# Masked cross-attention start-up: query weight ahead of the second rows, the first mask in halves, one query chunk moved to GpSimd, and two jumps over the general code placed later

## What was changed

Loads: the query weight moves ahead of the rows 2 and 3; the two parity columns (C_AM) move next to the identity, so that they come with it; the first set's mask is loaded as two column halves with a semaphore each (each again as two 64-row copies), and the rest of the constants moves behind them. SyncE's and VectorE's jump over the general code now stands behind their first loads, and behind the normalisation. The parity products for query chunk 1 of the first set move from VectorE to GpSimd, chunk 0 stays on VectorE with its high parts made first. The mask is turned into values in two halves, and GpSimd starts its part of the context only behind the first half. Query projections stand earlier in TensorE's and ScalarE's programs: three of the four are ahead of the first key unit.

```diff
--- before.py
+++ after.py
@@ -71,7 +71,7 @@
 WIN_SPLIT = 2 * NC * WIN_PIECES
 BIAS_AT = {DUOS - 4: (0, 1, 2), DUOS - 3: (3, 4), DUOS - 2: (5, 6, 7)}
-C_ID, C_I2, C_BLK, C_CM, C_AM, C_HS = 0, 128, 192, 200, 456, 458
+C_ID, C_AM, C_I2, C_BLK, C_CM, C_HS = 0, 128, 130, 194, 202, 458
 C_END = C_HS + NC * H
 V_BQ, V_BK, V_BV, V_CW, V_CB, V_D, V_QG = 0, 2, 4, 6, 22, 26, 30
@@ -522,44 +522,52 @@
                 sp.wait_ge(g_w_in, 64)
                 leave_general(sp)
+            def load_rows(g):
+                sp.dma_start(X[:, 2 * g:2 * g + 2, :], x[2 * P * g:2 * P * (g + 1), :].rearrange("(t p) d -> p t d", p=P)
+                             ).then_inc(x_in[g], 16)
...
+            def load_mask_half(n, done):
+                cols = slice(HALF * n, HALF * n + HALF)
+                for half in range(2):
+                    sp.dma_start(msk_b[0][S * half:S * half + S, cols].bitcast(I32), mask_tail[0][:, cols]).then_inc(done, 16)
...
+            load_rows(0)
+            load_rows(1)
+            sp.dma_start(cst[:, 0:C_I2], consts[:, 0:C_I2]).then_inc(ident_in, 16)
+            sp.dma_start(vec[:, :], vecs).then_inc(ident_in, 16)
+            load_weight(wq_s, wq, wq_in)
+            load_rows(2)
+            load_rows(3)
+            load_weight(wk_s, wk, wk_in)
+            load_context(0, 0)
             head = begin_general(sp, "sync")
             general_way()
             begin_usual(sp, "sync", head)
...
-            load_rows(0)
-            load_rows(1)
-            sp.dma_start(ident, consts[:, C_ID:C_ID + P]).then_inc(ident_in, 16)
-            sp.dma_start(vec[:, :], vecs).then_inc(ident_in, 16)
-            load_rows(2)
-            load_rows(3)
-            load_weight(wq_s, wq, wq_in)
-            load_weight(wk_s, wk, wk_in)
-            load_context(0, 0)
-            sp.dma_start(cst[:, P:], consts[:, P:]).then_inc(cst_in, 16)
             load_weight(wv_s, wv, wv_in)
             load_context(0, 1)
-            load_mask(0)
+            load_mask_half(0, msk_in[0])
+            load_mask_half(1, msk_in[1])
+            sp.dma_start(cst[:, C_I2:], consts[:, C_I2:]).then_inc(cst_in, 16)
             load_mask(1)
             for s_, w in ((win_s, winT), (wout_s, woutT)):
                 sp.dma_start(s_, w.rearrange("(c p) n -> p c n", p=P)).then_inc(w3_in, 16)
@@ -629,7 +637,6 @@
             begin_usual(pool, "gpsimd", head)
             pool.memset(own_inv[:, 0:P], 0.0).then_inc(warm_ready, 1)
             pool.wait_ge(ident_in, 32)
-            pool.wait_ge(cst_in, 16)
             def context_low(s, h):
@@ -639,18 +646,18 @@
             def pair_queries(s, c):
                 pool.wait_ge(q_ready, NC * (SB * s // (B // 2)) + c + 1)
-                done = 6 * (NC * (s - 1) + c)
+                step, done = (qp_first, 4) if s == 0 else (qp_ready, 6 * (NC * (s - 1) + c))
                 q = QF[:, c, SB * S * s:SB * S * (s + 1)].rearrange("p (b q) -> p b q", b=SB)
                 high, low = ([t[:, c, SB * s:SB * s + SB, a, :] for a in range(2)] for t in (QPH, QPL))
                 own = [par_of[:, a:a + 1].unsqueeze(1).broadcast_to([P, SB, S]) for a in range(2)]
                 for a in range(2):
-                    pool.tensor_tensor(high[a], q, own[a], ALU.mult).then_inc(qp_ready, 1)
+                    pool.tensor_tensor(high[a], q, own[a], ALU.mult).then_inc(step, 1)
                 for a in range(2):
-                    pool.wait_ge(qp_ready, done + a + 1)
-                    pool.tensor_tensor(low[a], q, high[a].bitcast(F32), ALU.subtract).then_inc(qp_ready, 1)
+                    pool.wait_ge(step, done + a + 1)
+                    pool.tensor_tensor(low[a], q, high[a].bitcast(F32), ALU.subtract).then_inc(step, 1)
                 for a in range(2):
-                    pool.wait_ge(qp_ready, done + 2 + a + 1)
-                    pool.tensor_tensor(low[a], low[a].bitcast(F32), own[a], ALU.mult).then_inc(qp_ready, 1)
+                    pool.wait_ge(step, done + 2 + a + 1)
+                    pool.tensor_tensor(low[a], low[a].bitcast(F32), own[a], ALU.mult).then_inc(step, 1)
             def split_input_weight(p):
@@ -661,7 +668,7 @@
             def mask_values(s):
-                pool.wait_ge(msk_in[s % 2], 32 * (s // 2 + 1))
+                pool.wait_ge(msk_in[s % 2], 32 * (s // 2 + 1 + s % 2))
                 for j in range(SB):
                     m = msk_b[s % 2][:, TAIL * j:TAIL * j + TAIL]
                     pool.tensor_scalar(m, m.bitcast(I32), 0.0, BIG, ALU.is_equal, ALU.mult).then_inc(msk_ready, 1)
@@ -687,7 +694,10 @@
                                    rinv[d % 2].rearrange("p b g -> p (b g)").unsqueeze(2).broadcast_to([P, 2 * PG, 32]),
                                    pairsel.rearrange("p (g m) -> p g m", g=2 * PG), ALU.mult).then_inc(rl_ready, 1)
+            pool.wait_ge(msk_ready, 1)
             context_low(0, 1)
+            pair_queries(0, 1)
+            pool.wait_ge(cst_in, 16)
             for d in range(DUOS):
                 s, i = d // (GS // 2), d % (GS // 2)
@@ -902,18 +912,18 @@
             ln_evac(0, 0)
             ln_evac(0, 1)
             inverse_std(0, 4, 2, 3)
+            act.wait_ge(eps_ready, 3)
+            queries(0, 0)
             inverse_std(0, 6, 2, 4)
             weight_high(wkh, wk_s, wk_in)
-            act.wait_ge(eps_ready, 3)
-            queries(0, 0)
+            queries(0, 1)
             ln_evac(0, 2)
             ln_evac(0, 3)
-            queries(0, 1)
             weight_high(wvh, wv_s, wv_in)
+            queries(1, 0)
             key_high(0)
-            queries(1, 0)
+            queries(1, 1)
             exp(0)
-            queries(1, 1)
             key_high(2)
             key_high(4)
             for g in range(GROUPS):
@@ -1171,9 +1181,6 @@
                                       ).then_inc(g_stat, 1)
                 leave_general(dve)
-            head = begin_general(dve, "vector")
-            general_way()
-            begin_usual(dve, "vector", head)
             qg = vec[:, V_QG:V_QG + NC]
@@ -1230,6 +1237,10 @@
             dve.tensor_scalar(bq_n[:, :], vec[:, V_BQ:V_BQ + NC], -SCALE, None, ALU.mult).then_inc(eps_ready, 1)
             norm_half(range(half, NT))
+            head = begin_general(dve, "vector")
+            general_way()
+            begin_usual(dve, "vector", head)
             def context_high(s, h):
                 wait(dve, kv_mm, UNITS * (s - 1) + (5, 8)[h] if s > 0 else 0)
@@ -1241,22 +1252,26 @@
                 dve.wait_ge(w_high, k + 1)
                 dve.tensor_tensor(lo[:, :, :], w, hi[:, :, :].bitcast(F32), ALU.subtract).then_inc(w_split, 1)
+            q_first = QF[:, 0, 0:SB * S].rearrange("p (b q) -> p b q", b=SB)
+            high, low = ([t[:, 0, 0:SB, a, :] for a in range(2)] for t in (QPH, QPL))
+            def pair_high():
+                dve.wait_ge(q_ready, 1)
+                for a in range(2):
+                    dve.tensor_scalar(high[a], q_first, par_of[:, a:a + 1], None, ALU.mult).then_inc(qp_first, 1)
+            pair_high()
             context_high(0, 0)
             weight_low(0)
             dve.wait_ge(ch_ready, 1)
             dve.tensor_tensor(cl[0][:, :, :], ctx_t[0], ch[0][:, :, :].bitcast(F32), ALU.subtract).then_inc(cl_ready, 1)
-            dve.wait_ge(cst_in, 16)
-            def pair_queries(c):
-                dve.wait_ge(q_ready, c + 1)
-                q = QF[:, c, 0:SB * S].rearrange("p (b q) -> p b q", b=SB)
-                high, low = ([t[:, c, 0:SB, a, :] for a in range(2)] for t in (QPH, QPL))
+            def pair_low():
                 for a in range(2):
-                    dve.tensor_scalar(high[a], q, par_of[:, a:a + 1], None, ALU.mult).then_inc(qp_first, 1)
-                for a in range(2):
-                    dve.wait_ge(qp_first, 4 * c + a + 1)
-                    dve.scalar_tensor_tensor(low[a], q, par_of[:, a:a + 1], high[a].bitcast(F32), ALU.mult, ALU.subtract
+                    dve.wait_ge(qp_first, a + 1)
+                    dve.scalar_tensor_tensor(low[a], q_first, par_of[:, a:a + 1], high[a].bitcast(F32), ALU.mult, ALU.subtract
                                              ).then_inc(qp_first, 1)
             def kv_evac(v):
@@ -1278,8 +1293,10 @@
                 s, c, j = group(g)
                 dve.wait_ge(s_mm, g // 2 + 1)
+                if g == 2:
+                    dve.wait_ge(msk_ready, 2)
                 if g % GS == 0:
-                    dve.wait_ge(msk_ready, s + 1 if s < 2 else 2 + SB * (s - 1))
+                    dve.wait_ge(msk_ready, (1, 3)[s] if s < 2 else 3 + SB * (s - 1))
                 wait(dve, t_mm, 2 * (g - 1))
                 dve.memset(gate[:, g % 2:g % 2 + 1], 0.0)
@@ -1328,9 +1345,15 @@
                 for t in (2 * s, 2 * s + 1):
                     ln_aggregate(1, t)
+            def mask_first(n, loads):
+                dve.wait_ge(msk_in[n], 32 * loads)
+                m = msk_b[0][:, HALF * n:HALF * n + HALF]
```

(28 more changed lines are left out.)

## The computation

```python
x = x + xattn(layernorm(x), ctx, ctx, mask, wq, bq, wk, bk, wv, bv, wo, bo)
x = x + ssm(layernorm(x), ...)          # input projection, convolution, scan, gate, output projection
x = x + attn3(layernorm(x), ...)        # q, k, v projection, two masked softmaxes chosen by token

def xattn(query, key, value, mask, ...):
    Q, K, V = proj(query, wq, bq), proj(key, wk, bk), proj(value, wv, bv)   # (b, 16, s, 16)
    scores = einsum('bhqd,bhkd->bhqk', Q, K) / sqrt(16)
    scores = where(mask == 0, -1e9, scores)
    attn = softmax(scores)
    return einsum('bhqk,bhkd->bhqd', attn, V).reshape(b, s, 256) @ wo + bo
```

## Baseline

| what | value |
|---|---|
| time, median of 3 runs | 225.03 us (224.22 to 226.07) |
| profiled execution: its own time | 225.42 us |
| profiled execution: span of its slowest core, of all cores | 223.6 us, 220.7 to 223.6 us |
| mean granted TensorE clock of the cores | 0.989 to 1.000 |
| busy share of the span | PE 92%, VectorE 79%, ScalarE 70%, GpSimd 48% |
| PE busy from 0 to 14 us, 14 to 28, 28 to 40, 40 to 60 | 7.12, 12.76, 10.05, 19.94 us |
| DMA throughput in the first slices of 5.59 us | 120, 119, 310, 244, 319, 267, 48 GB/s |
| first load issued by SyncE | 0.89 us |
| loads of the mask's tail, x8, each a copy to 64 partitions (two a set) | 256 KB each, 7.0 us to landing (median) |
| load of the rest of the constants | 181 KB, 7.4 us to landing |

### Profiler output for the unedited kernel

The page is one execution under the profiler, slowest core; times in us unless marked ns, Lnnn a source line. Parts: engine busy times, 40 slices in busy tenths (PEclk is TensorE's granted clock), DMA queues, the critical chain, the costliest instruction groups (busy, mean ns, idle before and its releaser), DMA issues.

```text
span 223.6 us, 5647 instructions; the slowest of 8 cores (220.7 to 223.6 us)
## 1 busy us (share of the span) xinstructions
PE 206.0 (92%) x2052; PEld 162.9 (73%) x2052; DVE 175.7 (79%) x570; ACT 156.2 (70%) x436; POOL 107.3 (48%) x143
## 2 busy tenths in 40 slices
PE   1878979999999999999999989989999989999975
PEld 1744657888888888888888878768856755585952
DVE  1568869897988889989998978898798798520783
ACT  2354439988999889988899998556998642255040
POOL 0000308997899671995620454272694157270040
PEclk9999999999999999999999999999999999999988
DMA  5599992105071037221120000022000000000000
GB/s 120 119 310 244 319 267 48 62 4 170 18 197 45 4 103 229 70 73 27 47 72 3 3 3 1 1 60 85 0 3 0 0 0 0 3 0 3 0 1 23
DMA packets 8018, 15.31 MB, mean 68 GB/s; under 512 B 1456, under 2 KB 4912, under 8 KB 7984
## 3 DMA queue, kind: packets, MB, share of 16 engines
q1 hardware_dynamic: 7984, 14.89, 23.6%
HBM read 14.75 MB, written 0.13 MB: 67 GB/s over the span
## 4 chain that ended last, share of the span: by engine, by line
PE 68%; DVE 11%; ACT 6%; DMA 5%; SPq 4%; issue 3%; POOL 1%; POOLq 0%; DVEq 0%
PE psT L1802 10%; PE psOK L1620 9%; PE psOK L1628 7%; PE psOK L1816 6%; DMA arena<-mask_tail 5%; PE psOK L1920 5%; PE psS L1786 5%; PE psS L1920 4%; ACT arena L890 3%; PE psT L2016 3%; PE psT L1920 3%; PE psOK L1837 2%; PE psOK L1824 2%; PE psOK L2016 2%; DVE arena L1287 2%
## 5 line engine op out<-in xcount | busy, mean ns | idle before, releaser
L890 ACT ACTIVATE arena<-arena 128x256 f32<-128x256 f32 x112 | 55.5, 502 | 0.7 <-DVE arena L1287 0.7
L1287 DVE CUSTOM_DVE_ANT_0 arena<-psS,arena 128x256 f32<-128x256 f32 x128 | 46.6, 420 | 3.9 <-issue 3.9
L898 ACT COPY arena<-psT 128x512 f32<-128x512 f32 x64 | 33.8, 581 | 2.0 <-PE psT L1802 1.5
L1802 PE MATMUL psT<-cst,arena 128*128 128x128 f32 x256 | 33.4, 273 | 0.9 <-ACT arena L898 0.9
L637 POOL TENSOR_TENSOR cl<-arena,ch 128x1024 fp32r<-128x1024 f32 x7 | 16.8, 2395 | 35.1 <-DVE ch L1237 35.1
L1802 PEld LDWEIGHTS psT<-cst,arena 128*128 128x128 f32 x256 | 29.2, 140 | 3.9 <-ACT arena L898 1.6
L686 POOL TENSOR_TENSOR arena<-arena,cst 128x256 f32<-128x256 f32 x16 | 9.9, 620 | 33.2 <-DVE arena L1293 33.0
L890 ACT ACTIVATION_READ_ACCUMULATOR arena<-arena 128x1 f32 x112 | 21.7, 194 | 0.0
L1628 PE MATMUL psOK<-wvh,ch 128*128 128x256 f32 x64 | 19.5, 304 | 0.1
L883 ACT ACTIVATE KH<-psOK,vec 128x512 fp32r<-128x512 f32 x16 | 11.0, 688 | 11.2 <-PE psOK L1620 11.2
L1628 PE MATMUL psOK<-wvh,cl 128*128 128x256 f32 x64 | 18.1, 283 | 0.0
(11 more groups left out here) (270 smaller groups left out, 520.6 us busy)
## 6 DMA issues: line engine op xcount, KB each, us to landing
arena<-ctx_tail SPq DMA_DIRECT2D x8, 512.0 KB, 6.0
win_then_head<-mask_head SPq DMA_DIRECT2D x8, 384.0 KB, 3.5
arena<-mask_tail SPq DMA_DIRECT2D x8, 256.0 KB, 7.0
X<-x SPq DMA_DIRECT2D x4, 256.0 KB, 4.5
win_then_head<-winT SPq DMA_DIRECT2D x1, 1024.0 KB, 13.3
arena<-wqkv SPq DMA_DIRECT2D x1, 768.0 KB, 4.2
late_weights<-woutT SPq DMA_DIRECT2D x1, 512.0 KB, 15.4
arena<-wq SPq DMA_DIRECT2D x1, 256.0 KB, 5.1
```

Source lines behind the costliest of these rows:

```text
L890: act.activation(SM[g % 2][:, k, :], SM[g % 2][:, k, :], ACT.Exp, bias=least(g, k), scale=-1.0, accum_out=sums[:, g % 4, k:k + 1]).then_in ...
L898: act.copy(PT[g % 2][:, 2 * h:2 * h + 2].rearrange("p k t q -> p (k t q)"), psT[h][:, :]).then_inc(pt_ready, 1)
L1287: dve.tensor_tensor_reduce(SM[g % 2][:, k, :], ps_s[k][:, TAIL * (g % 2):TAIL * (g % 2) + TAIL], msk_b[s % 2][:, TAIL * j:TAIL * j + TAIL] ...
L1802: mm = pe.transpose(psT[h][:, col:col + P], SM[g % 2][:, k, P * t:P * t + P], ident)
```

## Measured

Change in run time: +9.6%.

The changed kernel took 246.7 us (246.56 to 247.55) against 224.88 us of the kernel before, a ratio of 1.096 (95% interval 1.088 to 1.104): 21.8 us slower, where 222.7 us was predicted. In the profiled execution (246.62 us) the spans of the eight cores are 242.9 to 244.8 us.

What follows compares the result with a forecast made beforehand. The prediction took the first masked scores, waiting on the mask and its conversion on VectorE, to hold the start-up before TensorE runs unbroken from about 40 us. Sum: 225.0 - 2.8 + 0.5 = 222.7 us, range 220.6 to 225.4.

Steps and rivals of the forecast that it cites:

- brings nothing by itself: Start-up loads: the query weight's earlier place was given no gain, as keys set the start of the scores.
- The jump: VectorE's code jump after the normalisation, about 14 us: up to 3 us of fetch, delaying the context cast, 0.5 us lost.
- The adverse case: Code fetch at VectorE's late jump takes 4 us or more in crowded queues, key unit 0 starts 3 us late: 226 us.
- The gain: Start-up: masked scores begin at about 22.4 us instead of 25.1, 2.7 us less; third key unit caps it near 3 us.
- The sum: Whole kernel: 225.0 us, less 2.8 us gained at the start-up, plus 0.5 us for the jump, gives 222.7 us.
- The step that failed: Before the first masked scores: TensorE's scores stay ready at about 22.4 us, so masked scores can begin then, 2.7 us earlier.

## Afterwards

### Why the prediction was wrong

The measured time is 246.7 us, 21.8 us above the kernel before, and it has two causes that add up: TensorE ran at a lower granted clock for some 160 us, and VectorE stood still at its late jump. By medians of core spans: the kernel before 221.8 us; the changed kernel with VectorE's jump put back, on cores at full clock, 220.7 us; the full change on cores at full clock 228.9 us (six spans only); on cores at a granted clock of 0.81 243.8 us. So the jump costs 8.2 us, the clock 14.9 us, and all else brings 1.1 us.

- **The main cause, TensorE's clock, was not in the prediction at all.** The prediction said that the query weight's earlier place "brings nothing by itself", and gave the new order of TensorE's work no cost. With the weight there in time, and the second projection ahead of the second rows' transpositions, TensorE runs eight matmuls of 512 columns in one piece of 3.67 us, on all cores. Some 0.3 to 1.4 us after the end of this piece the granted clock fell from 1.00 to 0.81, and it stayed there to about 175 us, so that the whole attention, where TensorE is busy without a break, ran at it: the same transposition took 305 ns in the mean instead of 273 ns. The kernel before, with only the weight's load moved ahead and the two projections in one piece, went from 225.2 to 240.5 us. The changed kernel with the transpositions put back between the projections, its late jump kept, took 231.7 us in three of four executions. Counted over all runs, 49 of 84 pairs of cores fell with the one piece, and 5 of 140 without it (2 of 76 in the kernel before). That this order is the trigger is shown; why some pairs escape, and whether the full DMA beside it has a part in it, is not. The Trainium skill, "TensorE: Matmul & The Clock Gate", section "Seeing it yourself", tells of a peak-current limiter that takes the clock of a whole die to 13/16 (0.8125) once three of its cores run dense matmuls, and holds it while the load lasts. The trace agrees on the size, 0.81. It differs on the extent: here pairs of cores fell singly, as 4 and 5 did while 6 and 7 ran at 0.99 to 1.00. It differs on the holding too: the low clock lasted 159.2 to 159.8 us on each of twelve cores, and ended while TensorE was busy. The measurements decide.

- **The jump was seen but mis-sized.** The prediction read VectorE's first instruction at 4.21 us, ahead of it nothing awaited, took up to 3 us for fetching code, and put 0.5 us of that into the sum. At its new place VectorE stood still for 6.08 to 7.52 us over the cores. Ahead of the first work the jump ran beside half-empty queues (DMA share 0.46 in the first 4 us), took at most 3.4 us (without it VectorE's first instruction came at 0.81 us) and hid behind the first rows' load, which landed at 4.8 us. At 15.7 us it ran beside full ones (DMA share 1.05 and more from 16 to 19 us). With 2 MB of loads held back the gap fell to a mean of 4.74 us from 6.69 us and the cores at full clock to 227.0 us from 228.9 us, which shows that the load on the DMA engines sets part of its length. That the gap is the fetch of code is argued, from its place and from this, and no row shows the fetch itself. The Trainium skill, "Runtime: NRT & Kernel Launch", section "Instruction fetch mechanics", says that a taken jump to code outside the pages at hand forces a DMA fetch before execution goes on. The gap with no data missing agrees, and so does its dependence on the DMA load.

- **The adverse case was named with a mechanism that fits and the wrong size.** It had the fetch take 4 us or more and a time of 226 us. The jump alone, moved in the kernel before, gave 230.8 us, with VectorE standing still for 5.7 us in the mean. There it met 0.4 to 2.1 us of slack ahead of the context cast. In the changed kernel that slack is gone, and 8.2 us are lost for a gap of 6.7 us. TensorE's dry stretch of 6.69 us also sent its clock to 0.50, the 1.2 GHz level, where key unit 0 took 2.90 us against 1.91 us at full clock.

- **The gain was there, and smaller.** The sum took 2.8 us, 2.7 us of it for masked scores that begin earlier and 0.1 us for which it gives no source. The mask, out of GpSimd's way and halved, took 0.42 us instead of 1.87 us. With the jump put back the masked scores began at 22.8 us instead of 23.9 us, by the medians of the cores at full clock, and the median core span gained the same 1.1 us. The step that failed is that the scores would be ready at 22.4 us as before: they were ready 1.1 us later on the slowest core at full clock and 1.5 us later by medians, and after the mask VectorE waited 0.84 us for them. Two moves in the change itself did it. ScalarE now takes the first queries ahead of the second inverse standard deviation, and VectorE's normalisation waited up to 2.14 us for it. The high parts of the queries now stand ahead of the context cast on VectorE. So with the jump put back the cast began at 16.35 us instead of 15.56, and the low part of the first keys at 21.58 instead of 20.52.

### What to carry to other kernels

Before moving a jump over a large body of code, look at what the DMA engines carry at the new place: here the jump at the head of the program hid behind the first loads, and in the middle of them it cost 6 to 7.5 us of one engine's time. In a kernel on all cores, name the granted clock as a rival wherever a change packs large matmuls closer, and look at the clock of each core first when a time moves by more than the moved work is worth; here a rearrangement worth 1.1 us set off a lower clock that held for some 160 us and cost 15 us. And where an engine's program is reordered, follow what now stands behind the moved job: the queries placed earlier on ScalarE held up VectorE's normalisation by up to 2.14 us.

### What the runs showed of the hardware that was not expected

- The granted clock had a third value, 0.81, beside 1.00 and 0.50, and it acted as a ceiling: after a dry stretch it went 0.81, 0.50, 0.81.
- It was granted by pairs of cores: in all executions both cores of a pair fell or neither. Spans in one execution were 236.6 us for one pair and 220.6 us for three.
- It was held for 159.2 to 159.8 us on all twelve profiled cores that fell, in three kernels whose attention ended up to 10 us apart, and it ended with TensorE busy. From 40 to 160 us TensorE was busy 98% or more of each stretch of 20 us.
- In the kernel before, TensorE was busy without a break from 12.46 to 17.04 us, with eight 128-column transpositions between four and four of the same 512-column matmuls, and the granted clock stayed at 1.00.
- The DMA issue of SyncE's late jump showed no such gap: 0.5 us between its transfers at 6.5 and 7.0 us, against VectorE's 6 to 7.5 us. Whether that comes from the amount of code skipped wasn't tried.
